# Projections and attention in one program block, key and query transfers in the order of the heads, and unread products in TensorE's pauses

### Which function is being tuned?

```python
x = x + ffn(oscillator(x))                 # layer 0
x = x + moe(attention(x, mask))            # layer 1

def attention(x, mask, Wq, Wk, Wv, b):     # x: B x 256 x 512
    def proj(W):
        y = jnp.einsum('oc,bct->bto', W, x)
        return y.reshape(B, T, H, Dh).transpose(0, 2, 1, 3)
    Q, K, V = (proj(Wq), proj(Wk), proj(Wv))
    att = jnp.einsum('bhqd,bhkd->bhqk', Q, K) * (1.0 / math.sqrt(Dh))
    att = att + b[0]
    m = mask[:, None, None, :]
    att = att * m + (1.0 - m) * NEG_INF
    att = jax.nn.softmax(att, axis=-1)
    y = jnp.einsum('bhqk,bhkd->bhqd', att, V)
    return y.transpose(0, 2, 1, 3).reshape(B, T, C).transpose(0, 2, 1)
```

### What was edited?

The two blocks become one, on the same PSUM banks, so that waits on semaphores order their uses. SyncE issues the transfers in the order half 0 of the even heads (keys, then queries), half 0 of the odd heads, then half 1 likewise; heads 0, 1, 8 and 9 each wait for their own eight transfers. TensorE gets products of 512 columns that nobody reads: 16 after the projections, and in each of the turns 0 to 16, between the second score product and the transposes, 6 (turns 0 and 1) or 4 (later turns), written into a bank that the values of head i-2 overwrite later. The instructions of ScalarE and VectorE are those of before, in one block.

```diff
--- before.py
+++ after.py
@@ -1113,89 +1113,21 @@
         QR = sb("QR", [P, NH // 2, D], F16)
         KR = sb("KR", [P, NH // 2, D], F16)
         qkp = sb("qkp", [P, 2, 2, 2, D], F16)
-        qk_in = [sem(f"qk_in{i}") for i in range(2)]
+        qk_in = [[sem(f"qk_in{half}{r}") for r in range(2)] for half in range(2)]
         q_hi, q_lo, k_hi, k_lo = sem("q_hi"), sem("q_lo"), sem("k_hi"), sem("k_lo")
 
-        def spread(sp, half, which):
+        def spread(eng, half, r, which):
 
             for part in range(2):
-                sp.wait_ge(((q_hi, q_lo), (k_hi, k_lo))[which][part], half + 1)
+                eng.wait_ge(((q_hi, q_lo), (k_hi, k_lo))[which][part], half + 1)
                 for slot in ((2 * part, 2 * part + 1), (part, part + 2))[which]:
-                    for r in range(2):
-                        first = 64 * r + DH * slot
-                        sp.dma_start((QR, KR)[which][first:first + DH, 4 * half:4 * half + 4, :],
-                                     qkp[64 * r:64 * r + 64, which, half, part, :]).then_inc(qk_in[half], 16)
-
-        with ExitStack() as c1:
...
-            block = c1.enter_context(nc.Block())
...
-            @block.sync
...
-                spread(sp, 0, 1)
-                spread(sp, 0, 0)
...
-        early.close()
+                    first = 64 * r + DH * slot
+                    eng.dma_start((QR, KR)[which][first:first + DH, 4 * half:4 * half + 4, :],
+                                  qkp[64 * r:64 * r + 64, which, half, part, :]).then_inc(qk_in[half][r], 16)
+
+        kf = sb("kf", [P, 2, D])
+        q_mm, k_mm, v_mm = sem("q_mm"), sem("k_mm"), sem("v_mm")
+        k_full, v_hi, v_lo, ones_ok = sem("k_full"), sem("v_hi"), sem("v_lo"), sem("ones_ok")
         negL = sb("negL", [P, DC, D])
         nM = sb("nM", [P, 4, DC])
         ri = sb("ri", [P, 2, DC])
@@ -1203,9 +1135,10 @@
         PT = sb("PT", [P, 2, 2, DC, D], F16)
         yn = sb("yn", [P, 4, DC, 2 * DH])
         yf = sb("yf", [P, 2, DC, DH])
-        Lps = [ctx.enter_context(nc.psum_tensor(f"att_Lps{i}", [P, 512], F32)) for i in range(2)]
-        Tps = [ctx.enter_context(nc.psum_tensor(f"att_Tps{i}", [P, 512], F32)) for i in range(4)]
-        Ops = [ctx.enter_context(nc.psum_tensor(f"att_Ops{i}", [P, DC, 128], F32)) for i in range(2)]
+        kp, qp = banks[0:2], banks[2:4]
+        vp = [vp0] + [ctx.enter_context(nc.psum_tensor(f"att_vp{i}", [P, 512], F32)) for i in range(1, 4)]
+        Lps, Tps = kp, [qp[0], qp[1], vp[1], vp[2]]
+        Ops = [ps[:, :].rearrange("p (c n) -> p c n", n=128) for ps in (vp[3], vp[0])]
         s_L, s_neg, s_exp, s_T, s_hi, s_lo, s_pv, s_norm, s_y, s_ri = (
             sem("s_L"), sem("s_neg"), sem("s_exp"), sem("s_T"), sem("s_hi"), sem("s_lo"), sem("s_pv"),
             sem("s_norm"), sem("s_y"), sem("s_ri"))
@@ -1215,8 +1148,9 @@
 
         @block.sync
         def _(sp):
-            spread(sp, 1, 1)
-            spread(sp, 1, 0)
+            for half, r in ((0, 0), (0, 1), (1, 0), (1, 1)):
+                spread(sp, half, r, 1)
+                spread(sp, half, r, 0)
             prefetch(sp)
 
         @block.gpsimd
@@ -1234,8 +1168,10 @@
         @block.tensor
         def _(pe):
             def scores(h, qt):
-                if h % 8 == 0 and qt == 0:
-                    pe.wait_ge(qk_in[h // 8], 16 * 16)
+                if h % 8 < 2 and qt == 0:
+                    pe.wait_ge(qk_in[h // 8][h % 2], 16 * 8)
+                if h == 0 and qt < 2:
+                    pe.wait_ge(k_full, qt + 1)
                 wait(pe, s_neg, h * DC + qt - 1)
                 base = 64 * (h % 2)
                 pe.matmul(Lps[qt % 2][:, :], QR[base:base + 64, h // 2, qt * P:(qt + 1) * P],
@@ -1244,13 +1180,23 @@
             def transposes(h, kc):
                 if kc == 0:
                     pe.wait_ge(s_exp, h * DC + DC)
+                if h == 0:
+                    pe.wait_ge((q_lo, q_lo, v_lo, v_lo)[kc], (1, 2, 2, 3)[kc])
                 wait(pe, s_lo, DC * h + kc - DC + 1)
                 for qt in range(DC):
                     last = pe.transpose(Tps[kc][:, qt * P:(qt + 1) * P], Pr[:, h % 2, qt, kc * P:(kc + 1) * P], idS[:])
                 last.then_inc(s_T, 1)
 
+            def keep_busy(times, target):
+
+                for _ in range(times):
+                    pe.matmul(target, xh[:, 0, 0, 0:P], xh[:, 0, 1, :], start=True, stop=True, skip_group_check=True)
+
             def values(h):
                 pe.wait_ge(s_lo, DC * h + DC)
+                if h == 0:
+                    pe.wait_ge(ones_ok, 1)
+                    pe.wait_ge(v_lo, DC)
                 wait(pe, s_norm, h - 1)
                 for qt in range(DC):
                     out = Ops[h % 2][:, qt]
@@ -1262,10 +1208,32 @@
                                          start=False, stop=(kc == DC - 1), skip_group_check=True)
                 last.then_inc(s_pv, 1)
 
+            for ot in range(2):
+                for which, ps, done in ((1, kp, k_mm), (0, qp, q_mm)):
+                    for n, (wp, xp) in enumerate(((0, 0), (1, 0), (0, 1))):
+                        last = pe.matmul(ps[ot][:, :], wsp[:, wp, which, 1, ot * P:(ot + 1) * P], xh[:, xp, 1, :],
+                                         start=False, stop=(n == 2), skip_group_check=True)
+                    last.then_inc(done, 1)
+            for kc in range(DC):
+                n = 0
+                for wp, xp in ((0, 0), (1, 0), (0, 1)):
+                    for ct in range(0 if kc else 1, CT):
+                        last = pe.matmul(vp[kc][:, 0:C], xh[:, xp, ct, kc * P:(kc + 1) * P], wsp[:, wp, 2, ct, :],
+                                         start=(kc > 0 and n == 0), stop=(wp, xp, ct) == (0, 1, 1), skip_group_check=True)
+                        n += 1
+                last.then_inc(v_mm, 1)
+            pe.wait_ge(k_full, 1)
+            keep_busy(16, Lps[0][:, :])
+
             for i in range(NH + 2):
                 for qt, kcs in ((0, ()), (1, (0, 1)), (2, (2, 3)), (3, ())):
                     if i in HEADS:
                         scores(i, qt)
+                    if qt == 1 and i <= NH:
+                        if i == 0:
+                            pe.wait_ge(v_lo, DC)
+                        wait(pe, s_norm, i - 3)
+                        keep_busy(4 if i > 1 else 6, Ops[i % 2])
                     for kc in kcs:
                         if i - 1 in HEADS:
                             transposes(i - 1, kc)
@@ -1286,6 +1254,16 @@
                 wait(act, s_pv, h - 1)
                 act.activation(PT[:, h % 2, 0, kc, :], Tps[kc][:, :], ACT.Copy).then_inc(s_hi, 1)
 
+            for ot in range(2):
+                act.wait_ge(k_full, ot + 1)
+                act.activation(qkp[:, 1, ot, 0, :], kf[:, ot], ACT.Copy).then_inc(k_hi, 1)
...
+            dve.memset(V[:, :, :, 2 * DH:VW].rearrange("p k h x -> p (k h) x"), WS).then_inc(ones_ok, 1)
+            for ot in range(2):
+                dve.wait_ge(k_mm, ot + 1)
+                dve.scalar_tensor_tensor(kf[:, ot], kp[ot][:, :], -1 / (WS * DH ** 0.5), masks[:], ALU.mult, ALU.mult).then_inc(k_full, 1)
...
+    early.close()
```

More of the change, by code:

```diff
@@ L1123, in spread @@
                 for slot in ((2 * part, 2 * part + 1), (part, part + 2))[which]:
-                    for r in range(2):
-                        first = 64 * r + DH * slot
-                        sp.dma_start((QR, KR)[which][first:first + DH, 4 * half:4 * half + 4, :],
-                                     qkp[64 * r:64 * r + 64, which, half, part, :]).then_inc(qk_in[half], 16)
-        with ExitStack() as c1:
[L1130 to L1144, removed]
-            block = c1.enter_context(nc.Block())
-            @block.sync
-            def _(sp):
-                spread(sp, 0, 1)
-                spread(sp, 0, 0)
[L1153 to L1196, removed]
@@ L1287, in transposed_high @@
                 act.activation(PT[:, h % 2, 0, kc, :], Tps[kc][:, :], ACT.Copy).then_inc(s_hi, 1)
+            for ot in range(2):
+                act.wait_ge(k_full, ot + 1)
+                act.activation(qkp[:, 1, ot, 0, :], kf[:, ot], ACT.Copy).then_inc(k_hi, 1)
+                act.wait_ge(q_mm, ot + 1)
+                act.activation(qkp[:, 0, ot, 0, :], qp[ot][:, :], ACT.Copy, scale=1 / WS).then_inc(q_hi, 1)
+            for kc in range(DC):
+                act.wait_ge(v_mm, kc + 1)
+                act.activation(V[:, kc, :, DH:2 * DH], vp[kc][:, 0:C].rearrange("p (h d) -> p h d", h=NH),
+                               ACT.Copy).then_inc(v_hi, 1)
             for i in range(NH + 1):
@@ L1319, in transposed_low @@
                 dve.tensor_tensor(PT[:, h % 2, 1, kc, :], Tps[kc][:, :], PT[:, h % 2, 0, kc, :], ALU.subtract).then_inc(s_lo, 1)
+            dve.memset(V[:, :, :, 2 * DH:VW].rearrange("p k h x -> p (k h) x"), WS).then_inc(ones_ok, 1)
+            for ot in range(2):
+                dve.wait_ge(k_mm, ot + 1)
```

(10 more changed lines are left out.)

### What did one profiled run look like?

One profiled execution on the slowest core, in us unless ns is written; L12 is line 12 of the kernel. 1 busy time (PEld: TensorE's weight loads), 2 busy tenths in 40 slices (PEclk: granted clock), 3 DMA queues, 4 the chain that ended last, 5 costly groups with the idle time before them and its releaser, 6 DMA issues. The chain is left out here.

```text
span 1259.0 us, 81796 instructions; the slowest of 8 cores (1234.8 to 1259.0 us)
## 1 busy us (share of the span) xinstructions
PE 1143.9 (91%) x30410; PEld 1004.1 (80%) x30410; DVE 1175.4 (93%) x12380; ACT 581.9 (46%) x4616; POOL 492.5 (39%) x2367
## 2 busy tenths in 40 slices
PE   7888888888888888899999989999999886899898
PEld 5888888888888888899999888999988883566675
DVE  6999999999999999999999999999999974687797
ACT  4444444444444444444444444444444432667563
POOL 2444444444444444444444444444444440011100
PEclk9999999999999999999999999999999989555599
DMA  3111111120000010000000000000000000660000
GB/s 107 30 38 38 38 39 39 36 66 22 21 21 21 22 38 4 5 5 5 5 5 5 5 5 5 5 5 5 5 5 5 5 4 29 223 217 2 1 2 18
DMA packets 10449, 36.39 MB, mean 29 GB/s; under 512 B 1984, under 2 KB 4416, under 8 KB 9280
## 3 DMA queue, kind: packets, MB, share of 16 engines
q1 hardware_dynamic: 10048, 31.16, 8.0%
HBM read 28.53 MB, written 0.52 MB: 23 GB/s over the span
## 5 line engine op out<-in xcount | busy, mean ns | idle before, releaser
L288 PE MATMUL osc_state<-osc_Tl,osc_CW 128*128 128x48 f16 x16384 | 615.1, 184 | 84.9 <-DVE osc_Tl L683 76.0
L288 PEld LDWEIGHTS osc_state<-osc_Tl,osc_CW 128*128 128x128 f16 x16384 | 506.0, 96 | 148.9 <-DVE osc_Tl L683 129.4
L453 ACT ACTIVATE osc_T<-osc_state 128x2 f32<-128x2 f32 x2046 | 329.2, 172 | 556.2 <-PE osc_state L293 556.2
L321 PE MATMUL osc_main<-osc_Th,osc_CW 128*128 128x48 f16 x8192 | 329.5, 183 | 2.9 <-DVE osc_CW L543 2.9
L293 PE MATMUL osc_state<-osc_phi,osc_ID 128*128 128x2 f16 x2048 | 331.0, 171 | 0.7
L456 ACT ACTIVATE osc_square<-osc_state 128x2 f32<-128x2 f32 x2046 | 323.1, 167 | 0.0
L683 DVE TENSOR_TENSOR osc_Tl<-osc_T,osc_Th 128x2 f16<-128x2 f32 x2048 | 317.3, 161 | 1.8 <-ACT osc_T L453 1.7
L321 PEld LDWEIGHTS osc_main<-osc_Th,osc_CW 128*128 128x128 f16 x8192 | 261.6, 96 | 3.4 <-DVE osc_CW L543 3.4
L688 DVE SCALAR_TENSOR_TENSOR osc_cube<-osc_square,osc_state 128x2 f32<-128x2 f32 x1536 | 227.0, 150 | 0.0
L293 PEld LDWEIGHTS osc_state<-osc_phi,osc_ID 128*128 128x128 f16 x2048 | 195.9, 96 | 4.7 <-DVE osc_phi L692 1.5
L696 DVE SCALAR_TENSOR_TENSOR osc_R<-osc_state,osc_R 128x4 f32<-128x4 f32 x1536 | 185.9, 154 | 0.0
(11 more groups left out here) (191 smaller groups left out, 1921.0 us busy)
## 6 DMA issues: line engine op xcount, KB each, us to landing
stage<-w_up SPq DMA_DIRECT2D x16, 512.0 KB, 3.7
RU<-moe_up SPq DMA_DIRECT2D x4, 2048.0 KB, 18.7
stage_down<-w_down SPq DMA_DIRECT2D x16, 256.0 KB, 2.7
RD<-moe_down SPq DMA_DIRECT2D x1, 4096.0 KB, 38.1
RD<-coup SPq DMA_DIRECT2D x1, 1024.0 KB, 6.2
att_KR<-att_qkp SPq DMA_DIRECT2D x16, 64.0 KB, 2.5
att_QR<-att_qkp SPq DMA_DIRECT2D x16, 64.0 KB, 2.5
wst<-w_qkv SPq DMA_DIRECT2D x1, 768.0 KB, 6.4
```

Of the source, the lines that this page charges most:

```text
L288: return pe.matmul(state[:, 2 * par + m // 2, o:o + TILE], CW[:, 0, k, m * P:(m + 1) * P], Tl[:, par, k:k + 1].to_broadcast([P, TILE]), st ...
L321: ins = pe.matmul(main_ps[:, m * LANE:m * LANE + TILE], CW[:, wp, k, m * P:(m + 1) * P], Th[:, t % 2, k:k + 1].to_broadcast([P, TILE]), st ...
L453: act.activation(T[:, 1 + t % 2 if s == 0 else 0, half[h]], source(h), ACT.Tanh, scale=unit).then_inc(tanh_ready, 1)
```

### What were the times without the change?

| | us |
|---|---|
| time before, median of 3 runs (lowest to highest) | 1260.29 (1258.63 to 1261.27) |
| the profiled execution's own time | 1260.78 |
| span of its slowest core (core 3) | 1259.0 |
| span of core 4 | 1249.5 |
| span of core 6, the shortest | 1234.8 |

### What happened to the run time?

The edit saved 1.8% of the run time.

The changed kernel takes 1237.68 us (median; 1236.66 to 1239.23), the kernel before in the same session 1260.13 us. The ratio is 0.9824, with a 95% interval of 0.9807 to 0.9841: faster by 22.5 us, 1.8%. Ratios in this document compare only executions in the chip's faster state, in which neither die lags behind the other at a lower clock, so they can differ a little from the quotient of the medians. In the profiled execution the eight cores end between 1230.3 and 1237.2 us; before they ended between 1234.8 and 1259.0. The fastest core gained 4.5 us, the slowest 21.8.

A forecast was written before the change was run, and what follows sets the result against it. TensorE's clock bounds the attention, then VectorE. Core 3 gains 20.7 + 5 + 2, about 28 us, to 1231; core 4 gains only 7, ending near 1242, so 1241 us was predicted, range 1227 to 1255.

The forecast's parts named there:

- The limit: In the attention TensorE's clock sets the end, at full clock VectorE; core 3 gains 20.7 us from its heads.
- The products in the turns cost almost nothing: The four products of a turn cost 0.89 us, fall into the 0.97 us pause before the transposes, hardly delaying VectorE.
- The first score came earlier: At the attention's start the new transfer order brings the first score at about 1067.4 instead of 1072.4, 5 us sooner.
- The filled pause at the start: Before the first score 16 products of 0.22 us, 3.6 us together, fill the pause, so the clock should hold.
- The 2 us expected from the first heads: In the first heads of the attention, an estimated gain of 2 us, part of core 3's about 28 us.
- The core that was to set the end: Core 4, its experts at 0.81, gains only the start and the first heads, 7 us, and ends near 1242.
- The way to the slower side: One core falls to half clock and stays; products cost about 0.9 us a head, about 1269 us; slower 0.07.

### Why the prediction of 1241 us came near, and the three steps that failed

The main cause: the four unread products of 512 columns in each turn hold TensorE at its full clock on all cores, from 1085 to 1150 us, which is all but the first turns and the end of the heads; before, the slowest core had a granted clock of 0.50 there. With every unread product taken out the changed kernel took 1258.66 us, 0.9959 of the kernel before; with only the products of the turns it took 1238.94 us, 0.9816; the whole change gives 0.9824. So the products of the turns are worth 0.9959 - 0.9816, about 1.4% or 18 us, and the earlier transfers the other 5 us. That it is their work and not their mere presence was seen with products of 16 columns at the same places and with the same waits: the clock dipped in the heads, and the kernel took 0.9901 (0.9866 to 0.9936).

- **The limit was named rightly: the clock sets the end, and VectorE is next.** On the slowest core 15 heads took 95.2 us at a granted clock of 0.50 and take 73.7 us at 1.00, 21.5 us less; the forecast was 20.7. At full clock VectorE is busy 9.87 of 10 us, so a still faster TensorE would bring little there. The Trainium skill says on its page "TensorE: Matmul & The Clock Gate", in Part 1, that the slow clock is the default and that activity lifts it; with the products in the turns alone the trace agrees, as one core rose from 0.50 ahead of the first score to 1.00 within the first turns; that the slow clock is the default no run here shows. Without products another core stayed at 0.50 from 1120 to 1160 us though its TensorE was busy 10 of 10 us.
- **The products in the turns cost almost nothing, as forecast.** Forecast at 0.89 us, they take 1.04 us and fill the whole pause, which measured 0.97 us on a core at full clock. A turn is 5.25 us long with them, where it was 5.10 to 5.24 us on a core at full clock before, so they cost at most 0.15 us a turn.
- **The first score came earlier by the forecast amount.** 5 us were forecast from the issue times of the transfers. From the first projection to the first score it was 14.0 us and is 9.2. With the transfers put back in their old order and all else kept the kernel took 0.9862 of the time before, so the order is worth about 0.4%, 5 us.
- **The filled pause at the start was given credit that it does not have.** The prediction had the 16 products after the projections hold the clock into the heads. With them alone the kernel took 0.9959 of the time before, no better than with none; without them and with those of the turns 0.9816. On some cores they carry the clock over the wait for the transfers. But in the whole change seven of the eight cores still show it at 0.66 to 0.78 in a window of 5 us in heads 0 and 1, where TensorE has little to do, and the products of the turns bring it back either way.
- **The 2 us expected from the first heads were not there.** From the first score to the first normalisation it was 17.6 us and is 18.4. Head 1 now waits 2.43 us for transfers of its own, which come after those of head 0. So the attention of core 3 became 25.6 us shorter, where about 28 were forecast.
- **The core that was to set the end was the wrong one.** The prediction had one core or another left at a granted clock of 0.81 in the experts, as core 4 had been (79.9 us from the first expert product to the end), and put the end at 1242 us for that. In the profiled execution after, all cores show 1.00 in the experts from 1190 us on; that stretch of core 4 took 69.8 us, and the core ended at 1231.3. Why 0.81 was granted before and not after stays open. That it was absent is not owed to the unread products: in the profiled execution without any of them no core shows 0.81 in the experts either.
- **That 1241 lies near 1238 is in part luck.** The core that was to end last gained 18 us where 7 were forecast, 10 of them in the experts. Core 3, for which the same working gave 1231 us, ended last of the eight, at 1237.2: it reached the attention 4.5 us later than before, which the change does not touch, and its attention gained 25.6 us and not 28. The eight cores end within 7 us of each other.
- **The way to the slower side did not come about.** A core that stays at half clock would have paid for the products; with the products of the turns no core of a profiled execution stayed there past the first turns, even when the clock had been lost before the first score.

The time is that of the slowest of eight cores, and this is why the fall of the clock cost so much: before, one core kept its clock in most heads and ended at 1234.8 us, another lost it and ended at 1259.0. The change brought the best core 4.5 us and the worst 21.8.

What stays open beside the 0.81 is how few columns would do. Products of 16 columns at the same places gave 0.9901 (0.9866 to 0.9936), with the clock falling and coming back within the heads; widths between 16 and 512 were not run.

### What carries over to other kernels?

When TensorE's granted clock differs between cores that run the same stretch, compare their turns: the difference is what a held clock would bring, and the metric pays for the worst core. If another engine is the limit at full clock, unread products in TensorE's regular pauses are worth a try, as they paid here; size them to the pause, put them into every turn rather than only ahead of the loop, and make their target a bank that is free there. Before giving credit to several parts of such a change, take each out alone: here the products of the turns brought 18 us, the order of the transfers about 5, and the products at the start nothing that could be measured. The merging of the blocks was not taken out alone.

### What did the runs show of the hardware?

- With no unread products the clock was lost in a steady loop with one pause of 0.97 us in each turn of 5.24 us, a wait for ScalarE's exponentials, TensorE busy 8.17 of 10 us, and not only behind a long stall. The Trainium skill tells of both on the page "TensorE: Matmul & The Clock Gate": of stalls on transfers under "HAM oscillation — how this bites in real kernels", of short pauses between groups of products under "A second HAM failure mode: psum-queue depth-cycling". The second, where the clock swings to and fro, is like what two cores of that execution show in the heads (one of them has 0.87 in a window of 10 us and 1.00 again 20 us later); on the core with these turns the clock did not swing back but stayed at 0.50 for some 50 us.
- On that core the profile showed TensorE busy 10 of 10 us from 1120 to 1160 us at half clock, and the clock still stayed at 0.50. A score product that took 0.39 us at full clock took 0.60, so the same work fills more of the busy column, and a full column did not mean that the clock came back. With the four products more in each turn it came back within the first turns.
- Four products of 16 columns, with their weight loads, took 0.26 us and did not hold the clock as those of 512 columns did: a window of 10 us in the middle of the heads had a granted clock of 0.83, and the next one 1.00 again. In that profiled execution no core stayed at half clock for 20 us in the heads once the first turns were over; without any products six of eight stayed there for 30 us or more.
- The granted clock of 0.81 in the experts, on two cores of the kernel before, went with a longer stretch: from the first expert product to the end one of them took 79.9 us, and 69.8 us after the change, at 1.00.
